# One program block for both layers, with layer-one keys and FFN work placed in the last attention group

## The diff under test

The two blocks become one. The second layer's tiles are laid over named tiles of the first, and their transfers wait for the semaphores of those. `tail_step` counts the steps from the start of the last group (0 to 7) on through the drain (8 to 10), and each engine gets two hooks in its step loop, `early` and `late`. The first four key items, the turning of the FFN weights (now through one PSUM bank), the turned tiles 0 to 3 and the FFN tiles 0 and 1 go into these steps; the other four key items stand between later FFN tiles. Lines that only moved or were indented anew are left out.

```diff
+        bias = over("kT", "bias", [P, E])
+        weight = over("straight", "weight", [P, KC, E])
+        wT_hi, wT_lo = over("wv_hi", "wT_hi", [P, KC, E], F32R), over("cosT", "wT_lo", [P, KC, E], F32R)
+        w_hi, w_lo = (over(f"wq_{n}", f"l1_w_{n}", [P, KC, E], F32R) for n in ("hi", "lo"))
+        last_xn = over("v_hi", "last_xn", [P, NB, E])
+        c_raw = over("cT_hi", "l1_ctx", [P, NB, E])
...
+        ring = [over(under, f"ring{k}", [P, KC, E])[:, :, :]
+                for k, under in enumerate(("probs", "pT_lo", "wv_hi", "cosT", "raw_big", "wq_hi", "wq_lo", "straight", "qT"))]
...
-            return (0, i // 2, i % 2) if i < 2 * KC else (1, i % KC, i // KC - 2)
+            return i // (2 * KC), i % KC, i // KC % 2
...
+        def tail_step(g, step):
+            return step + UNITS * (g - LAST) if isinstance(g, int) and g >= LAST else None
...
 @block.sync, behind the attention loads
+                sp.dma_start(b1[:, :, :], a["b1"]).then_inc(g_bias, 16)
+                sp.wait_ge(wo_lo_s, KVH * GR)
+                sp.dma_start(w_raw[1], a["wq1"]).then_inc(g_in[1], 16)
+                sp.wait_ge(rope_sum, ITEMS_ALL)
+                sp.dma_start(weight[:, :, :], w_parked).then_inc(f_words, 16)
+                sp.wait_ge(score_mm, UNITS_ALL)
+                sp.dma_start(bias[:, :], a["fbias"].partition_broadcast(P)).then_inc(f_small, 16)
...
+                sp.wait_ge(o_mm, UNITS_ALL)
+                early(0)
+                sp.wait_ge(y_mm, UNITS_ALL)
+                early(1)
+                sp.wait_ge(g_mm, 2 * KC)
+                sp.dma_start(c_raw[:, :, :], a["ctx"]).then_inc(g_ctx, 16)
+                sp.wait_ge(f_added, NB)
...
+                early(2)
+                early(3)
+                sp.wait_ge(g_wlo, 2 * KC)
+                early(4)
...
+                sp.wait_ge(g_mm, 4 * KC)
+                early(5)
+                early(6)
                 sp.wait_ge(g_smm, 2)
-                for k in range(EARLY, RING - 2):
-                    sp.dma_start(ring[k], a["ew"][k]).then_inc(w_in[k], 16)
+                early(7)
+                early(8)
                 keep_rows(TILES)
...
 @block.gpsimd
+                def late(s):
+                    if s == 4:
+                        weights_rest(0, range(2))
+                    if s == 5:
+                        weights_rest(0, range(2, KC))
...
 @block.scalar
+                def early(s):
+                    if s == 5:
+                        ffn_upper(0)
+                        act.wait_ge(g_bias, 16)
+                        keep(0)
+                    if s == 6:
+                        keep(1)
+                    if s == 7:
+                        norm_sqrt(act, 2, HALVES[0])
+                        keep(2)
+                    if s == 8:
+                        keep(3)
+                def late(s):
+                    if s == 4:
+                        weights_upper(0)
+                    if s == 5:
+                        ffn_upper(1)
+                    if s == 6:
+                        ffn_upper(2)
+                    if s == 7:
+                        ffn_upper(3)
+                    if s == 8:
+                        norm_upper(act, 1, 0)
+                        norm_upper(act, 1, 1)
...
+                keep(7)
+                weights_upper(1)
+                norm_upper(act, 2, 2)
+                norm_upper(act, 2, 3)
...
 @block.vector
+                def late(s):
+                    if s == 5:
+                        ffn_rest(1)
+                    if s == 6:
+                        ffn_rest(2)
+                        norm_spread(dve, 1, HALVES[0])
+                    if s == 7:
+                        ffn_rest(3)
+                        norm_rstd(dve, 2, HALVES[0])
+                        norm_apply(dve, 1, 0, xn1)
+                        norm_apply(dve, 1, 1, xn1)
+                    if s == 8:
+                        norm_apply(dve, 1, 2, xn1)
+                        norm_apply(dve, 1, 3, xn1)
+                        norm_rest(dve, 1, 0)
+                        norm_rest(dve, 1, 1)
+                    if s == 9:
+                        dve.wait_ge(f_small, 16 * 5)
+                        add_forward(0)
+                        norm_rest(dve, 1, 2)
+                        norm_rest(dve, 1, 3)
+                    if s == 10:
+                        norm_spread(dve, 1, HALVES[1])
+                        forward_stats(0)
...
-                dve.wait_ge(g_wlo, 2 * KC)
                 for t in HALVES[1]:
                     norm_apply(dve, 2, t, last_xn)
...
 @block.tensor
+                def ffn_turn(c):
+                    pe.wait_ge(f_words, 48)
+                    if c:
+                        pe.wait_ge(f_lo, c)
+                    for r in range(KC):
+                        mm = nc.tensor.transpose(psum[7][:, r * P:(r + 1) * P], weight[:, r, c * P:(c + 1) * P], ident[:, :])
+                    mm.then_inc(f_turned, 1)
+                def early(s):
+                    if s == 5:
+                        ffn_turn(0)
+                        project1(0)
+                    if s == 6:
+                        project1(1)
+                    if s == 7:
+                        project1(2)
+                    if s == 8:
+                        project1(3)
+                def late(s):
+                    if s == 5:
+                        ffn_turn(1)
+                    if s == 6:
+                        ffn_turn(2)
+                    if s == 7:
+                        ffn_turn(3)
+                    if s == 8:
+                        pe.wait_ge(exp_done, UNITS_ALL)
+                        norm_turn(pe, 1, 0, xn1)
+                        norm_turn(pe, 1, 1, xn1)
+                    if s == 9:
+                        forward(0)
+                        norm_turn(pe, 1, 2, xn1)
+                        norm_turn(pe, 1, 3, xn1)
+                    if s == 10:
+                        forward(1)
...
                 group(KVH, False)
-                project(2)
-                project(3)
-                forward(0)
-                project(4)
-                forward(1)
-                project(5)
                 forward(2)
-                project(6)
+                norm_turn(pe, 1, 4, xn1)
+                norm_turn(pe, 1, 5, xn1)
                 forward(3)
-                project(7)
-                pe.wait_ge(ln_lo, 2 * NB)
+                norm_turn(pe, 1, 6, xn1)
+                norm_turn(pe, 1, 7, xn1)
+                project1(4)
                 forward(4)
+                project1(5)
                 forward(5)
+                project1(6)
                 norm_turn(pe, 2, 0, last_xn)
                 norm_turn(pe, 2, 1, last_xn)
                 forward(6)
+                project1(7)
                 norm_turn(pe, 2, 2, last_xn)
                 norm_turn(pe, 2, 3, last_xn)
                 forward(7)
-                project(8)
-                project(9)
+                project1(8)
+                project1(9)
```

More of the change, by code:

```diff
@@ new lines, in program @@
+        pos_row = sb("pos_row", [P, NB], U32)
+        gates_raw = sb("gates_raw", [P, 4])
+        ctx_raw = over("wo_hi", "ctx_raw", [P, KC, T])
+        xn = over("qT", "xn0", [P, NB, E])
+        rotary = over("pT_hi", "rotary", [P, NB, 2 * D])
+        mask_raw = over("oT_hi", "mask_raw", [P, NB, S], I32)
+        wmask_raw, wmask_float = (over("wo_lo", f"wmask_{n}", [P, KC, E], dt) for n, dt in (("raw", I32), ("float", F32)))
+        raw_v1 = over("oT_lo", "raw_v1", [P, KC, D])
+        bank_rope = psum[0:2]
@@ new lines, in program @@
+        bank_scores = psum[2:4]
+        bank_pT, bank_o, bank_y, bank_v = psum[4:8]
+        in_small, in_ident, in_mask = (sem(f"in_{n}") for n in ("small", "ident", "mask"))
+        in_x, in_rot = ([sem(f"in_{n}{half}") for half in range(2)] for n in ("x", "rot"))
+        in_ctx = [sem(f"in_ctx{c}") for c in range(KC)]
+        opening_step, rot_turned, rot_kept, ctx_hi, ctx_lo = (
+            sem(n) for n in ("opening_step", "rot_turned", "rot_kept", "ctx_hi", "ctx_lo"))
+        big_in, k_in, v_in = sem("big_in"), sem("k_in"), sem("v_in")
@@ new lines, in program, with steps, unit @@
+        pT_mm, pT_hi_s, pT_lo_s = sem("pT_mm"), sem("pT_hi_done"), sem("pT_lo_done")
+        o_mm, o_hi_s, o_lo_s = sem("o_mm"), sem("o_hi_done"), sem("o_lo_done")
+        y_mm, y_added = sem("y_mm"), sem("y_added")
+        ITEMS_OF_STEP = [[5], [6], [7], [8, 9], [10], [11], [12], [13, 14]]
+        FIRST_ITEMS = [0, 1, 2, 3, 4]
+        KEY_ITEMS = (0, 5)
+        FILLS = NB // 2
+        FILL_OF_STEP = {0: 0, 1: 1, 2: 2, 4: 3}
+        def steps(g):
+            whole = not isinstance(g, int)
+            for step in range(3 if not whole and g == KVH else UNITS):
+                def unit(u):
+                    if not whole and (g * UNITS + u < 0 or g * UNITS + u >= KVH * UNITS):
+                        return None
+                    return u
```

(275 more changed lines are left out.)

1167 lines of the change are left out of this document (418 added, 749 removed).

## What the kernel has to compute

```python
x = x + tanh(g_xattn[0]) * L0_xattn(layernorm(x), ctx)     # 32 heads in 8 groups, rotary
x = x + tanh(g_ffn[0])   * L0_ffn(layernorm(x))            # x @ W.T + bias, W dequantised
x = x + tanh(g_xattn[1]) * L1_xattn(layernorm(x), ctx)     # Q = x Wq.T + bq, K = ctx Wk.T + bk
x = x + tanh(g_ffn[1])   * L1_ffn(layernorm(x))            # 32 experts, top 2
```

## The kernel as it stood

| what | value |
|---|---|
| median of three runs | 916.9 us |
| profiled execution | span 912.7 us |
| TensorE matmuls busy | 840.6 us (92%) |
| VectorE busy | 656.2 us (72%) |
| ScalarE busy | 397.0 us (43%) |
| GpSimd busy | 427.1 us (47%) |
| second block's first matmul | 625.85 us from the start |

### One profiled run, no edit

One profiled execution on the slowest core, in us unless ns is written; L12 is line 12 of the kernel. 1 busy time (PEld: TensorE's weight loads), 2 busy tenths in 40 slices (PEclk: granted clock), 3 DMA queues, 4 the chain that ended last, 5 costly groups with the idle time before them and its releaser, 6 DMA issues. The chain is left out here.

```text
span 912.7 us, 13118 instructions
## 1 busy us (share of the span) xinstructions
PE 840.6 (92%) x4337; PEld 702.5 (77%) x4337; DVE 656.2 (72%) x1300; ACT 397.0 (43%) x1009; POOL 427.1 (47%) x386
## 2 busy tenths in 40 slices
PE   5878999999999999999999999977989999989990
PEld 4766888888888888888888888866878687777870
DVE  3776888766778876778876688774473557999975
ACT  4634334333424424325333433434124446878970
POOL 5488447535436634635733643512020048876730
PEclk9999999999999999999999999998999969999995
DMA  8302101101101100200300120006100556999817
GB/s 333 155 1 93 70 1 59 59 1 47 70 1 46 69 0 0 77 39 0 115 0 0 46 92 1 1 1 239 55 1 12 205 211 223 356 333 342 324 38 277
DMA packets 23641, 91.13 MB, mean 100 GB/s; under 512 B 6576, under 2 KB 7088, under 8 KB 15776
## 3 DMA queue, kind: packets, MB, share of 16 engines
q1 hardware_dynamic: 17440, 81.00, 24.1%
q0 software_dynamic: 6144, 9.46, 2.9%
HBM read 86.23 MB, written 14.68 MB: 111 GB/s over the span
## 5 line engine op out<-in xcount | busy, mean ns | idle before, releaser
L361 POOL TENSOR_TENSOR qT<-straight,turned 128x512 f32<-128x512 f32 x64 | 82.5, 1290 | 147.5 <-DVE turned L572 147.5
L458 ACT ACTIVATE probs<-bank,negmax 128x128 f32<-128x128 f32 x256 | 90.5, 365 | 130.3 <-DVE negmax L583 130.2
L572 DVE TENSOR_TENSOR turned<-bank,sinT 64x512 f32<-64x512 f32 x160 | 110.2, 688 | 2.2
L134 PE MATMUL bank<-wo_hi,oT_hi 128*128 128x512 f32 x256 | 101.3, 396 | 8.0 <-DVE oT_lo L596 6.2
L134 PE MATMUL bank<-xT_hi,wq_hi 128*128 128x512 f32 x256 | 105.7, 413 | 1.1 <-POOL wq_lo L340 1.1
L135 PE MATMUL bank<-xT_lo,wq_hi 128*128 128x512 f32 x256 | 101.5, 397 | 0.0
L136 PE MATMUL bank<-xT_hi,wq_lo 128*128 128x512 f32 x256 | 101.3, 396 | 0.0
L135 PE MATMUL bank<-wo_lo,oT_hi 128*128 128x512 f32 x256 | 100.6, 393 | 0.0
L136 PE MATMUL bank<-wo_hi,oT_lo 128*128 128x512 f32 x256 | 100.6, 393 | 0.0
L465 ACT ACTIVATE pT_hi<-bank 128x512 fp32r<-128x512 f32 x64 | 38.3, 598 | 133.1 <-PE bank L738 133.1
L570 DVE TENSOR_TENSOR straight<-bank,cosT 128x512 f32<-128x512 f32 x80 | 55.3, 691 | 48.2 <-PE bank L136 43.7
(11 more groups left out here) (228 smaller groups left out, 2101.3 us busy)
## 6 DMA issues: line engine op xcount, KB each, us to landing
ring<-in_ew SPq DMA_DIRECT2D x28, 1024.0 KB, 8.5
raw_big<-in_wq SPq DMA_DIRECT2D x8, 1024.0 KB, 4.8
raw_big<-in_wo SPq DMA_DIRECT2D x8, 1024.0 KB, 4.8
early_w<-in_ew SPq DMA_DIRECT2D x8, 1024.0 KB, 8.1
ring<-picked SPq DMA_DIRECT2D x8, 512.0 KB, 7.3
raw_k<-in_wk SPq DMA_DIRECT2D x8, 256.0 KB, 5.0
ctx_raw<-in_ctxT SPq DMA_DIRECT2D x4, 512.0 KB, 5.9
raw_v<-in_wv SPq DMA_DIRECT2D x8, 256.0 KB, 4.8
```

The source lines that it names most:

```text
L134: nc.tensor.matmul(out_, hi, r_hi, start=start, stop=False)
L361: nc.gpsimd.tensor_tensor(dst, straight[:, k, :], turned[:, k, :], ALU.add).then_inc(rope_sum, 1)
L458: ex = nc.scalar.activation(probs[:, u % 2, h, :], bank_scores[u % 2][:, h * S:(h + 1) * S], ACT.Exp, bias=negmax[:, u % UNITS, h:h + 1], ...
L572: last = nc.vector.tensor_tensor(turned[dst, k, :], bank[src, :], sinT[src, tok], ALU.mult)
```

## Timing with the edit

Run time went down by 1.5%.

| | before | after |
|---|---|---|
| median | 915.9 us (4 runs, 914.9 to 919.8) | 903.0 us (4 runs, 899.6 to 906.4) |
| ratio, 95% interval | | 0.9847 (0.9809 to 0.9886) |
| span of the profiled execution | 912.7 us | 904.6 us |
| the stretch (below) | 193.5 us | 179.2 us |
| first layer-one score to first turned expert tile | 60.7 us | 60.1 us |

The account below looks back on a forecast made before the run. TensorE was taken to bound the stretch, moved work paying only where it fills short waits. 916.9 - 13.5 (filled waits, lower clock) + 2 (new waits) + 0.5 (stall before queries) = 905.9 us, range 900 to 913.

Parts of the forecast that it names:

- The waits that could be filled: Last attention group and seam: six oT_lo waits 6.2 us, key-weight wait 5.0 us, lower clock 2.3 us; 13.5 us together.
- The key weights rounded four steps ahead: At the seam: with weights rounded four steps ahead, the 5.0 us wait for the layer-one key weights should vanish.
- New waits: Last group: ScalarE rounds four chunks at once, one softmax late; FFN weights fetched only after the last rotation; 2 us cost.
- The stall before the layer-one queries: Later FFN stretch: TensorE loses 2.2 us before the second half's queries; left as is, 0.5 us added.
- The way to the other side: Seven steps each delayed 1.8 us, 12.6 us back, plus 3 to 4 us before the queries: 919.5 us; slower given 0.07.

## Review

### Why the prediction was right, and where it was wrong

The forecast was 905.9 us (900 to 913), 11.0 us under the 916.9 us then known; the kernel took 903.0 us, 13.0 us under the kernel before. The main cause is the one that was forecast: TensorE bounds this stretch, and work that it has to do anyway now fills its waits in the last attention group, in the drain and across the seam of the two blocks. From the middle of attention group 6 to the first layer-one score it took 179.2 us instead of 193.5 us, idle 4.0 us instead of 14.4 us, and its matmuls took 175.2 us instead of 179.1 us, with fewer of them at the lower clock. With the single block kept and the placement taken back, the kernel took 917.8 us against 916.7 us for the kernel before, and the waits for oT_lo (7.0 us) and for the rounded key weights (4.2 us) were back. What the joined block is worth alone stays open: that run had a wait in the drain 1.8 us longer than before and eight more slow matmuls, which could hide some 3 us.

- **The waits that could be filled, 6.2 + 5.0 us, and 2.3 us of lower clock behind the second: right.** The six waits for oT_lo are gone. The forecast had all six in the last group; three stood there (2.9 us) and three in the drain (3.3 us). Each of these six steps now has a key item or FFN work of 0.4 to 2.8 us behind which VectorE's and ScalarE's chain can end. The 5.0 us wait at the seam is gone too. With the single block and nothing placed in the last group the stretch took 196.6 us, and with only the key matmuls put back behind the drain 184.7 us. So 5.5 us of the way to 179.2 us came from the key matmuls. Of the other 11.9 us about 9 us came from the rounding and the FFN work in the last group and about 2.9 us from an earlier square root ahead of the queries, by an estimate from the waits and slow matmuls there.
- **The key weights rounded four steps ahead, so that no wait for them is left: wrong.** Their first use moved ahead as well. The new kernel rounds them at the end of step 4 of the last group (ScalarE from 588.46 us, GpSimd from 589.20 us), and the first key item stands in step 5. TensorE waited 2.0 us for GpSimd's part.
- **New waits, taken as 2 us for a late softmax and for FFN weights fetched late: the size came out by luck.** Neither of these two waits is in the trace; ScalarE had the four chunks rounded at 590.7 us, and its next softmax began at 592.06 us. The 2.0 us are the wait for the rounded key weights. What the sum left out is the clock: the nine matmuls behind that wait started about 0.43 us apart instead of 0.24 us, about another 1.7 us. With the first key item moved to the end of its step, the wait and the slow matmuls went, 0.7 us of another wait came, and the stretch shrank by 2.9 us to 176.3 us (899.1 us in all).
- **The stall before the layer-one queries, left as it was and charged 0.5 us more: wrong in sign.** I looked at the two normalised tiles that now come behind the rounding of the query weights, and did not see that in the old order a square root stood behind that rounding: VectorE waited 3.0 us for it, just when it had the most to do. The new order takes the root earlier. TensorE's wait there fell from 2.4 to 1.1 us, and the granted clock, which had been 0.82 to 0.84 from 675 to 685 us, stayed at 1.00. With this one line moved in the kernel before, the wait was 1.4 us, the clock 1.00, and the way from the seam to the first layer-one score 2.6 us shorter (913.7 us in all against 916.7 us).
- **The way to the other side, a softmax late in each of seven steps: did not happen.** There is no wait for oT_lo left, though ScalarE rounds four chunks in one step, in 2.2 us.

The total came out close in part because the misses had opposite signs, which is luck: 13.5 us forecast and found, 3.7 us of new cost instead of 2, and about 3 us won instead of 0.5 us lost before the queries (1.3 us of wait, and some 3.4 us of the ten that ran at the half clock, so 1.7 us). That makes 12.8 of the 14.3 us on the stretch; the last 1.5 us are in TensorE's busy time. Most of it may be the ends of instructions ahead of a wait. Eight score matmuls count as 1.06 us busy when a wait follows, and otherwise the next instruction starts 0.8 to 0.9 us after their start; for four transposes it is 0.60 against 0.43 us. TensorE waited ten times on the stretch before and three times after, and 7 x 0.2 = 1.4 us is an estimate from these rows, not shown by a run. The median moved less than the stretch, 13.0 us, within what the runs scatter.

### What to carry to other kernels

At a seam between two stages, first sum TensorE's waits on both sides and the matmuls behind them that run at the lower clock: this sum, here 13.5 us, is what moved work can win; the joined block without the moved work was no faster (917.8 us against 916.7 us). Put the rounding of the next stage's weights a full step ahead of its first matmul, since here a wait of 2 us cost nearly twice that. When the order on a helper engine changes, read what the small operations (a square root over four numbers) were waiting behind, and what now waits behind them. Before a difference of 1 or 2 us between two traces is given a cause, count the slow matmuls in both.

### What the hardware showed beyond expectation

A wait of about 2 us can be followed by the lower clock, and a wait of the same length at the same place need not be. In the kernel after, the granted clock is 1.00 to 590 us, and then, behind transposes and that wait:

```profile
585.00:590.00 5.00, 3.47 (x24) 2.91 (x22) 3.40 (x8) 3.88 (x13) 1.84 (x2) 1.00 0.19 80
590.00:594.00 4.00, 3.48 (x9) 2.79 (x10) 2.17 (x8) 2.61 (x11) 1.84 (x3) 0.61 0.00 0
594.00:600.00 6.00, 6.00 (x35) 5.09 (x34) 2.19 (x4) 2.13 (x5) 3.40 (x3) 0.98 0.00 0
```

In the kernel before, a wait of 1.77 us in the drain left the clock at 1.00, and the next matmuls started 0.23 us apart. In the kernel before with one later line of ScalarE moved, where the instructions are the same up to there, a wait of 1.81 us at the same place was followed by eight matmuls about 0.43 us apart, some 1.5 us lost. And behind the same wait of 4.96 us at the seam eleven matmuls were slow in the one and eight in the other. What decides is not shown. The two levels are 1.2 and 2.4 GHz. The Trainium skill, TensorE: Matmul & The Clock Gate, section "What's actually happening", says that the default state is throttled and that activity releases it; the rows agree in that the pace is back at 0.24 us after nine matmuls.

Two of VectorE's operations took longer while GpSimd worked, one with both inputs in SBUF and a `tensor_scalar`. Two rows of the kernel after, the first with GpSimd idle and the second while it rounds the query weights (665.04 to 670.06 us): the same update of x takes 0.75 and 1.65 us.

```profile
661.70 0.75 DVE L1064 SCALAR_TENSOR_TENSOR x<-summed,gates,x 128x512 f32<-128x512 f32 x1
...
665.04 5.02 POOL L602 TENSOR_TENSOR l_w_lo<-raw_big,l_w_hi 128x512 fp32r<-128x512 f32 x4 [50.24 <-ACT l_w_hi L750]
...
668.97 1.65 DVE L1064 SCALAR_TENSOR_TENSOR x<-summed,gates,x 128x512 f32<-128x512 f32 x1
```

In the kernel before, two normalised tiles took 2.47 us under the same rounding and 0.99 us after it:

```profile
666.75 5.44 POOL L1030 TENSOR_TENSOR l_w_lo<-words,l_w_hi 128x512 fp32r<-128x512 f32 x4 [37.06 <-ACT l_w_hi L1123]
...
668.57 2.47 DVE L104 TENSOR_SCALAR words<-x,meanvar,rstd 128x512 f32<-128x512 f32 x2
...
673.38 0.99 DVE L104 TENSOR_SCALAR words<-x,meanvar,rstd 128x512 f32<-128x512 f32 x2
```

The Trainium skill, SBUF — State Buffer, section "Who interferes with whom", says that a VectorE instruction with two SBUF inputs contends with a GpSimd instruction that reads SBUF, and that `tensor_scalar` can contend for the shared pair of ports; the rows agree. Transfers are not needed for it: in the kernel before none ran from 665 to 675 us (DMA share 0.00).

Left open: the 5.7 us wait for the third gather of expert tokens in the profiled run of the new kernel. That gather was issued at 746.70 us, behind a transfer of expert weights issued at 742.29 us, and TensorE could go on at 753.21 us. The three experiments on the new kernel, with the same code there, waited 2.5, 0.3 and 0.2 us for gathers between 736 and 790 us. So it is not shown to belong to the change, and what sets it was not tried.
